# Reordering the second half of a batch round in a fused two-layer transformer kernel

### Which function is being tuned?

```python
x = x + attn0(layernorm(x))      # l2-normed q, k; (q k^T / scaling) v; no softmax
x = x + ffn0(layernorm(x))       # sum of gate_e * w2_e(silu(w1_e x) * (w3_e x)), two shared experts
x = x + attn1(layernorm(x))      # causal softmax, 16 heads of 8, then Wo
# layer 1 FFN:
rms = jnp.sqrt(jnp.mean(xf * xf, axis=-1, keepdims=True) + EPS)
xn = xf / rms * norm_weight      # xf: the layernorm of x
logits = xn @ router_weight.T + router_bias
probs = softmax(logits)
_, idx = top_k(logits.T, 512)    # over all 8192 tokens, so after the last batch
x = x + combine(expert_ffn(xn[idx], idx), probs)
```

### What was edited?

In the second half the key-major fills are no longer grouped by pair; their order is written out by number and some are placed between the block steps of `outputs(k)`. The transposes and the division of the last head group (`turn_outputs(3)`, `norm(3)`) move into the next first half. The norm's statistics, the row, its transposes and the router matmuls of batch t move from the first half to the second, into the bank `facc` and own tiles (`t_*`, `rowT`). `up(f, 0)` waits for `f_nT` only. A one-column activation at the start of each half uses the half's function. The DMA queue takes `part_dmas` and half of `back_dmas` ahead of `row_dmas`. The diff, cut to its core, in the order SyncE, GpSimd, TensorE, ScalarE, VectorE:

```diff
--- before.py
+++ after.py
                 both(max_dmas, i)
+                part_dmas(i + 1)
+                back_dmas(i + 1, 0)
                 row_dmas(i - 1)
-                part_dmas(i + 1)
-                both(back_dmas, i + 1)
+                back_dmas(i + 1, 1)
             n = BATCH - 1
...
-                    if t is not None and e == 5:
-                        power(b_rs[:], b_ve[:], "s_vart", "s_rst", 2 * t + 1)
...
+                if t is not None:
+                    power(t_rs[:], t_ve[:], "s_vart", "s_rst", 2 * t + 1)
+                    power(t_rs2[:], t_ve[:], "s_vart", "s_rst", 2 * t + 2)
...
-            def t_turn_row(t):
+            def t_turn_row(t, r):
                 pe.wait_ge(S["s_row"], t + 1)
+                if r is not None:
+                    pe.wait_ge(S["s_r1"], 2 * r + 2)
+                else:
+                    pe.wait_ge(S["s_vp"], BATCH)
                 for q in range(Q):
-                    last = pe.transpose(bo[:, q * P:(q + 1) * P], row[:, q, 0:D], ident[:])
+                    last = pe.transpose(facc[:, q * P:(q + 1) * P], row[:, q, 0:D], ident[:])
                 last.then_inc(S["s_T4"], 1)
 
             def t_router(t):
                 pe.wait_ge(S["s_nT4"], t + 1)
                 for q in range(Q):
-                    last = pe.matmul(bo[:, q * E1:(q + 1) * E1], lhsT=b_nT[:, q * P:(q + 1) * P], rhs=router_w[:], start=True, stop=True)
+                    last = pe.matmul(facc[:, q * E1:(q + 1) * E1], lhsT=rowT[:, q * P:(q + 1) * P], rhs=router_w[:], start=True, stop=True)
                 last.then_inc(S["s_l1"], 1)
 
-            T_STEPS = {1: t_turn, 2: t_out, 8: t_turn_row, 9: t_router}
+            T_STEPS = {1: t_turn, 2: t_out}
+
+            def turn_outputs(b, k):
+                pe.wait_ge(S["s_oT"], 4 * b + k + 1)
+                for q in range(Q):
+                    last = pe.transpose(bo[:, q * P:(q + 1) * P], oT[:, q * P:(q + 1) * P], ident[:])
+                last.then_inc(S["s_tr"], 1)
 
...
                 if f is not None:
                     up3(f, 0)
+                if t is not None:
+                    turn_outputs(t, 3)
                 fill(2)
...
+                def fills(*ns):
+                    if b is None:
+                        return
+                    for n in ns:
+                        if n == 0:
+                            pe.wait_ge(S["s_mx0"], 16 * PARTS * (b + 1))
+                            pe.wait_ge(S["s_red"], FILLS * (b + 1))
+                        if n == FILLS // 2:
+                            pe.wait_ge(S["s_mx1"], 16 * PARTS * (b + 1))
                         if n >= 3:
                             pe.wait_ge(S["s_exp"], FILLS * b + n - 2)
                         scores(pe, b, n, True)
 
-                def outputs(k):
+                def outputs(k, *beside):
+                    if b is None:
+                        return
...
-                    last.then_inc(S["s_pv"], 1)
-
-                def turn_outputs(k):
-                    pe.wait_ge(S["s_oT"], 4 * b + k + 1)
-                    for q in range(Q):
-                        last = pe.transpose(bo[:, q * P:(q + 1) * P], oT[:, q * P:(q + 1) * P], ident[:])
-                    last.then_inc(S["s_tr"], 1)
+                        if blk == Q - 1:
+                            last.then_inc(S["s_pv"], 1)
+                        fills(*beside[blk:blk + 1])
...
-                if_b(lambda: turn_maxima(b, 1))
-                if_f(lambda f: f_kvq(f, 0))
-                if b is None:
-                    if_f(lambda f: f_kvq(f, 1))
-                    if_r(r_turn)
-                    if_r(r_q)
-                else:
-                    pair_scores(0, lambda: if_f(lambda f: f_kvq(f, 1)))
-                    if_r(r_turn)
-                    pair_scores(1, lambda: if_r(r_q))
-                    pair_scores(2)
+                def if_t(step, *args):
+                    if t is not None:
+                        step(t, *args)
+
+                if_f(f_kvq, 0)
+                fills(0, 1, 2)
+                if_f(f_kvq, 1)
+                fills(3, 4)
+                if_b(turn_maxima, 1)
+                if_r(r_turn)
+                fills(5, 6, 7)
+                if_r(r_q)
+                fills(8, 9, 10, 11)
+                outputs(0, 12, 13, 14)
                 if_r(r_k)
-                if b is not None:
-                    outputs(0)
-                    pair_scores(3, lambda: turn_outputs(0))
+                fills(15, 16, 17)
+                if_b(turn_outputs, 0)
+                fills(18, 19)
                 if_f(f_kv)
-                if b is None:
-                    if_f(f_kvo)
-                    if_f(f_out)
-                    if_f(f_turn_x1)
-                else:
-                    pair_scores(4, lambda: if_f(f_kvo))
-                    outputs(1)
-                    if_f(f_out)
-                    pair_scores(5, lambda: turn_outputs(1))
-                    pair_scores(6)
-                    outputs(2)
-                    pair_scores(7, lambda: if_f(f_turn_x1))
-                    turn_outputs(2)
+                fills(20, 21)
+                outputs(1, 22, 23, 24)
+                if_f(f_kvo)
+                if_t(t_turn_row, r)
+                fills(25, 26, 27)
+                if_b(turn_outputs, 1)
+                fills(28, 29)
+                if_f(f_out)
+                fills(30, 31)
+                outputs(2, 32, 33, 34)
+                if_t(t_router)
+                fills(35, 36)
+                if_f(f_turn_x1)
+                fills(37)
+                if_b(turn_outputs, 2)
+                fills(38, 39)
                 if_f(f_gate)
-                if_r(r_v)
-                if b is not None:
-                    outputs(3)
-                    turn_outputs(3)
+                if r is not None:
+                    if t is not None:
+                        pe.wait_ge(S["s_l1c"], t + 1)
+                    r_v(r)
+                outputs(3)
...
+                if f is not None:
+                    act.activation(warm[:], m_b[:, 0:1], ACT.Silu)
...
-                        if e == 9:
-                            act.wait_ge(S["s_T4"], t + 1)
-                            act.activation(b_nT[:], bo[:], ACT.Copy, scale=norm_col[:]).then_inc(S["s_nT4"], 1)
...
                 if b is not None:
+                    act.activation(warm[:], m_b[:, 0:1], ACT.Exp, scale=0.0)
+                exps(0, 4)
+                if b is not None:
                     copy(nmT[:, 1], bo[:].bitcast(BF16)[0:PARTS * HEADS // 2, 0:SEQ], "s_nmt", 2 * b + 2, "s_nmT")
-                exps(0)
                 if r is not None:
                     copy(b_nT[:], facc[:], "s_T3", r + 1, "s_nT3")
+                exps(5, 5)
                 if f is not None:
                     act.wait_ge(S["s_kvqe"], Q * f + Q)
                     act.activation(sq[:].rearrange("p q (w d) -> p q w d", w=2), kvq[:].rearrange("p q (w d) -> p q w d", w=3)[:, :, 0:3:2],
...
+                exps(25, 26)
+                if t is not None:
+                    act.wait_ge(S["s_T4"], t + 1)
+                    act.activation(rowT[:], facc[:], ACT.Copy, scale=norm_col[:]).then_inc(S["s_nT4"], 1)
+                exps(27, 36)
...
-            T_STEPS = {3: t_x3, 4: t_stats, 5: t_square, 7: t_row}
...
+                if t is not None:
+                    norm(t, 3)
                 for e in range(U0):
                     if f is not None:
                         product(f, e)
-                    if t is not None and e in T_STEPS:
-                        T_STEPS[e](t)
+                    if t is not None and e == 3:
+                        t_x3(t)
...
-                if t is not None:
-                    t_logits(t)
...
+                    fc.b = f
+                    if_b(norm, 2)
+                    if_f(f_logits)
+                    if_f(f_gates)
+                    if_f(f_rank)
+                    if_b(outputs, 3)
                     return
                 if_r(r_norm)
-                if_f(lambda f: f_bias(f, 0))
+                if_f(f_bias, 0)
                 if_r(r_center)
-                if_f(lambda f: f_bias(f, 1))
+                if_f(f_bias, 1)
                 if_f(f_l2)
                 if_r(r_rest, 0)
                 if_f(f_scale)
+                if_b(outputs, 0)
                 if_r(r_rest, 1)
-                outputs(0)
-                norm(0)
+                if_t(t_stats)
+                if_b(norm, 0)
                 if_f(f_kvm)
-                outputs(1)
-                norm(1)
+                if_t(t_square)
+                if_b(outputs, 1)
+                if_t(t_row)
+                if_b(norm, 1)
                 if_f(f_x1)
-                outputs(2)
+                if_b(outputs, 2)
+                if_t(t_logits)
```

More of the change, by code:

```diff
@@ L159, in build_kernel @@
         row = sb1("row", [P, Q, D])
-        b_rs2 = sb1("b_rs2", [P, Q])
-        b_sc = sb1("b_sc", [P, Q])
```

(108 more changed lines are left out.)

### What does the profiler show before the change?

The page is one execution under the profiler, slowest core; times in us unless marked ns, Lnnn a source line. Parts: engine busy times, 40 slices in busy tenths (PEclk is TensorE's granted clock), DMA queues, the critical chain, the costliest instruction groups (busy, mean ns, idle before and its releaser), DMA issues.

```text
span 1926.7 us, 35198 instructions
## 1 busy us (share of the span) xinstructions
PE 1563.0 (81%) x10840; PEld 985.6 (51%) x10840; DVE 1219.8 (63%) x3591; ACT 838.3 (44%) x1755; POOL 517.3 (27%) x498
## 2 busy tenths in 40 slices
PE   3889999899999999898989898989898831257675
PEld 2455555565655555565555555555564421145554
DVE  5566859586868686867767676858583448831111
ACT  0436363635454554545454546353635323423332
POOL 1322212131303131312122222212121020028886
PEclk7879999999999999999999999999999665578978
DMA  2031121303030303030212121121203000034443
GB/s 69 2 76 49 37 64 26 80 9 83 12 77 12 77 12 82 15 74 29 61 39 50 43 46 53 36 53 36 62 22 78 13 12 0 1 66 93 88 89 60
DMA packets 83244, 90.77 MB, mean 47 GB/s; under 512 B 19520, under 2 KB 73024, under 8 KB 78528
## 3 DMA queue, kind: packets, MB, share of 16 engines
q1 hardware_dynamic: 71872, 80.76, 16.7%
q0 software_dynamic: 11264, 8.92, 3.4%
HBM read 58.95 MB, written 29.92 MB: 46 GB/s over the span
## 4 chain that ended last, share of the span: by engine, by line
PE 55%; DVE 18%; issue 12%; POOL 5%; ACT 5%; DMA 3%; DVEq 1%; SPq 1%; ACTq 0%; POOLq 0%
PE fa L666 7%; PE ba L573 6%; PE bo L812 6%; PE fa L660 6%; PE ba L578 5%; PE facc L676 3%; PE fa L676 3%; POOL out L545 2%; PE ba L928 2%; ACT probs L989 2%; DVE passed L1455 2%; PE ba L580 2%; PE ba L575 2%; PE bo L819 2%; DVE nm L1228 1%
## 5 line engine op out<-in xcount | busy, mean ns | idle before, releaser
L989 ACT ACTIVATE probs<-ba 128x512 f32<-128x512 f32 x640 | 330.7, 641 | 103.6 <-PE ba L575 102.8
L450 POOL TENSOR_TENSOR x<-x,gd 128x512 f32<-128x512 f32 x144 | 182.4, 1267 | 675.2 <-ACT gd L964 629.4
L573 PE MATMUL ba<-QT,KT 75*128 75x512 bf16 (+3 forms) x1024 | 253.8, 309 | 39.5 <-ACT probs L989 28.7
L578 PE MATMUL ba<-KT,QT 72*128 72x512 bf16 (+3 forms) x1024 | 248.2, 306 | 18.9 <-DVE nm L1231 12.1
L575 PE MATMUL ba<-mask_k,identb 128*128 128x128 bf16 x1024 | 194.9, 223 | 0.0
L580 PE MATMUL ba<-mask_q,identb 128*128 128x128 bf16 x1024 | 192.8, 223 | 0.0
L1228 DVE TENSOR_REDUCE nm<-ba 128x1 f32<-128x512 f32 x256 | 174.3, 681 | 27.0 <-PE ba L580 26.9
L666 PE MATMUL fa<-f_nT,w 128*128 128x512 f32 x320 | 175.3, 630 | 12.3 <-DVE hh L1220 11.9
L573 PEld LDWEIGHTS ba<-QT,KT 75*128 75x128 bf16 x1024 | 101.5, 99 | 158.5 <-ACT probs L989 107.0
L660 PE MATMUL fa<-f_nT,w 128*128 128x512 f32 x320 | 173.5, 624 | 1.2 <-ACT sc L1020 1.2
L578 PEld LDWEIGHTS ba<-KT,QT 72*128 72x128 bf16 x1024 | 101.1, 99 | 119.5 <-issue 32.3
(11 more groups left out here) (274 smaller groups left out, 2855.3 us busy)
## 6 DMA issues: line engine op xcount, KB each, us to landing
QT<-qk_parts SPq DMA_DIRECT2D x96, 192.0 KB
KT<-qk_parts SPq DMA_DIRECT2D x96, 192.0 KB
qk_parts<-qkp SPq DMA_DIRECT2D x32, 384.0 KB, 2.5
fc<-in_L_ffn_fc_weight SPq DMA_DIRECT2D x32, 256.0 KB, 3.1
xin<-in_L_attn_x SPq DMA_DIRECT2D x16, 256.0 KB, 7.1
qk_parts<-qkp SPq DMA_DIRECT2D x16, 256.0 KB, 2.7
out<-x SPq DMA_DIRECT2D x16, 256.0 KB, 2.3
xn_rows<-row SPq DMA_DIRECT2D x16, 256.0 KB, 2.4
```

What stands on the lines that cost most here:

```text
L450: pool.tensor_tensor(x1[:], x1[:], gd[:, e % 2], ALU.add).then_inc(S["s_x1g"], 1)
L573: pe.matmul(bank[:, col:col + w], lhsT=KT[0:K_ROWS, head, blk * P:(blk + 1) * P], rhs=QT[0:K_ROWS, head, blk * P:], start=True, stop=False)
L578: pe.matmul(bank[:, col:col + w], lhsT=QT[0:QK_ROWS, head, blk * P:(blk + 1) * P], rhs=KT[0:QK_ROWS, head, 0:w], start=True, stop=False)
L989: act.activation(probs[:, pair % 3, f_], ba[n % 3][:], ACT.Exp, scale=SCALE).then_inc(S["s_exp"], 1)
```

### How fast was the old version?

| what | value |
|---|---|
| median of three runs | 1927.63 us (1927.26 to 1934.12) |
| profiled execution's own time | 1928.53 us |
| its span | 1926.7 us |
| TensorE matmul (PE) busy | 1563.0 us, 81% |
| VectorE (DVE) busy | 1219.8 us, 63% |
| ScalarE (ACT) busy | 838.3 us, 44% |
| GpSimd (POOL) busy | 517.3 us, 27% |
| mean granted clock | 0.908 |

### Faster or slower?

The edit saved 2.1% of the run time.

The changed kernel takes 1887.7 us (median of four runs, 1885.89 to 1888.15) against 1928.18 us for the kernel before; the ratio is 0.9785, 95% interval [0.9772, 0.9798]. That is 40.5 us less. The profiled execution took 1888.15 us, its span is 1885.8 us.

A forecast was written before the change was run, and what follows sets the result against it. TensorE was taken to bound the rounds; router wait 1.8, oT 1.4 and probs 1.0 us make 4.2 us a round, over about 15 rounds 63 us, so 1928 - 63 = 1865 us, range 1818 to 1915.

The forecast's parts named there:

- three waits of TensorE: TensorE's waits for oT, probs and the row's copy ahead of the router: 2.1, 2.0 and 1.8 us a round.
- row and router only change halves, and the second half has scores to cover them: Row and router of batch t: nothing is computed less, and second-half scores cover the moved work; no time given.
- the strongest way to the slower side: Second half: VectorE's oT copies queue behind statistics, powers and row; 1.2 us a round more, 1946 us; slower 0.13.
- The router wait: TensorE's wait for the row's copy ahead of the router, taken as gone: 1.8 us a round.
- The oT wait: TensorE's wait for oT, 2.1 us a round, of which two thirds were to go: 1.4 us.
- The probs wait: TensorE's wait for probs, 2.0 us a round, of which half was to go: 1.0 us.
- the row leaves the chain of maxima and products: VectorE, first half: the row, 0.93 us for b_sc and its start, leaves the chain where maxima and products wait.
- The spread of the fills: Second half: ScalarE, busy 27.38 of 42.0 us, has room for fills spread more evenly; no time of its own.

### Why the prediction held in direction and missed in size

The prediction was 1865 us, faster by 63 us: three waits of TensorE shrink by 4.2 us a round, over 15 rounds. Measured were 1887.7 us, faster by 40.5 us (ratio 0.9785 [0.9772, 0.9798]), inside the range of 1818 to 1915 us. The forecast of faster was right; the gain came out a third smaller than the sum, and one step behind it failed.

**The main cause of the outcome.** Three parts carry the 40.5 us, by what comes back when each is undone. The new order of the second half, with what goes along with it, gives about 21 us: with row, router and last transposes put back the kernel took 1906.8 us, and TensorE's wait for `probs` had fallen from 28.7 to 13.5 us. The late transposes of the last head group give some 8 us by the medians (1906.8 against 1898.6 us with row and router back alone, intervals that touch) and 6.4 us by the rounds of the profiles; TensorE's wait for oT is 14.0 us with them and 26.1 us without. The move of row and router relieves VectorE in the first half (42.96 to 39.97 us busy, and the half went from 50.4 to 45.1 us), but as the change makes it that is worth 10.9 us only (1898.6 us with it undone). Inside the 21 us the parts were not all taken out alone: leaving out the one-column activations cost nothing (1881.4 us), and the fills between the output steps cost time, so the order of fills and maxima, the experts' earlier start and the DMA order remain, and their shares are open.

**The failed step: "row and router only change halves, and the second half has scores to cover them".** The scores could not cover the row, because VectorE runs in its program order and the row stood behind the second head group's oT copy. VectorE idled 3.00 us a round for outputs that the row does not use, TensorE then waited 1.84 us for the row (35.0 us over the kernel, 6.9 before), and about a microsecond later its granted clock was 0.57 and 0.58 in two windows of 2 us. With the two VectorE steps swapped, the row made ahead of that copy, and nothing else, the kernel took 1836.05 us: 51.7 us less, an ordinary round of 85.80 instead of 89.25 us. The prediction had named this queue as the strongest way to the slower side, but priced it only as one all-or-nothing case and left it out of the sum.

**The router wait** was taken as 1.8 us a round. The row read held three waits of 1.2 us in a stretch of 190 us, a little over two rounds, which caught one at 703 us and one at 887 us near its ends; there is one a round. They went (17.6 to 0.8 us over the kernel), so the term was right in kind and should have been 1.2 us: over 15 rounds, 9 us of the 22 us missed.

**The oT wait** was to shrink by 1.4 us a round; it shrank by 16.6 us over the kernel, 1.1 a round. **The probs wait** was to shrink by 1.0; it shrank by 14.2 us, 0.95 a round. The first came out a fifth smaller, the second held.

**What the sum lacked on the good side:** the relief of VectorE in the first half. The prediction said that the row leaves the chain of maxima and products and gave it no time; the waits for hh and nm fell by about 20 us, 1.3 a round, and were back at 28.0 us (27.7 before the change) with row and router put back.

**What it lacked on the bad side, beside the row:** two waits that grew, by 5.6 us for the DMA that brings the maxima and by 4.9 us for `f_nT` (0.7 us a round together), and the clock. Before, the clock fell once a round behind the router wait, which ended at 795.06 us (window of the kernel before):

```profile
797.00:799.00 2.00, 2.00 (x11) 1.57 (x11) 0.36 (x2) 1.06 (x2) 0.00 (x0) 0.50 0.00 0
```

After, it fell once a round behind the row wait. The removed wait could thus not bring its clock along until the row wait went too: then the granted clock was 1.00 from 300 to 1400 us, against 0.98 in the kernel before and in the changed one. The low stretch costs about as much as the wait: on the same instructions 5.23 against 3.59 us, 1.64 us a round, and without the one-column activations 89.5 us for a round with it and 87.9 us for one without it.

The Trainium skill, "TensorE: Matmul & The Clock Gate", section "HAM oscillation — how this bites in real kernels", describes a kernel where a wait for a DMA in every tile sends the array back to the half rate in each. The changed kernel's trace agrees, here with a wait for VectorE: all eleven rounds looked at have the wait and the low stretch. But the wait by itself does not decide it, as four of eleven rounds without the one-column activations have the same wait and no low stretch.

**The spread of the fills**, which the prediction counted on for the probs wait, cost time where it goes between the output steps: with those nine fills put ahead of the steps the kernel took 1877.6 us, and 1829.0 against 1836.05 us when the row wait was gone as well. The probs wait stayed at 17.5 us without the spread, against 28.7 before the change, so most of its fall comes from something else in the change; the rest of the new order is the likely part, which no run isolates.

### What carries over to other kernels?

When a step moves to another stage, look at what stands ahead of it in the program order of its own engine, not only at what it needs: a row that stood behind a copy for which VectorE idled 3.00 us took 51.7 of the 62.5 us that its move was worth. Look behind a wait of TensorE for a low stretch of the clock and price it too (1.6 us behind 1.84 us here), and expect the clock's share only when the last such wait of the round is gone. Before two kernels are compared by their mean round, sort the rounds by whether they have a low stretch: the mean hid 0.3 to 0.8 us a round here. When a wait is turned into time per round, divide by the number of times in the row, not by the number of rounds that the stretch seems to hold.

### What did the runs show of the hardware that was not expected?

In the changed kernel a wait of 1.84 us in a thin stretch (TensorE busy for 2.16 of 4 us) was followed by 4 us at a granted clock of 0.57 and 0.58, which cost nearly as much again, 1.64 us. In the kernel without the one-column activations, the same wait was followed by a low stretch in some rounds (89.5 us) and by none in others (87.9 us), with TensorE busy for 2.16 us of the 4 us around the wait in both kinds (708 to 712 us and 796 to 800 us).

Thirty-two output matmuls cut into four pieces by bf16 fills took 2.98 us against 2.36 us in one piece by their modelled ends, and 2.72 against 2.29 us from start to start. The kernels agree in sign: with the clock alike, a round with three such steps was 0.5 us longer.

The table load on ScalarE took 1.28 us in every case, and a next activation that waited for nothing began at once: load at 778.01 us, activation at 779.31 us.

```profile
778.01 1.28 ACT L1016 ACT_TABLE_LOAD   x1
779.31 0.20 ACT L1016 ACTIVATE warm<-m_b 128x1 f32<-128x1 f32 x1
```

The Trainium skill, "ScalarE: Activation LUTs", section "What ACT_TABLE_LOAD costs", has 1283 ns for the load, which the trace confirms, and about 1380 ns of drain on top, which does not show as a gap here, neither behind the load nor ahead of it (the activation before it ended at 777.99 us): the measurement decides.
